# A two-layer decoder on one core: the order and the banks of layer 0's tiles, and the seam between the layers

### What is the reference?

```python
x = _layernorm(x + _L0_attn_ref(x, ...))      # RWKV: xr = x + xx*time_mix_r, ...; scan; (attn*g) @ W_o.T; norm
x = _layernorm(x + _L0_xattn_ref(x, ctx, ...))  # 16 heads of 64: softmax(q k^T * scale + masks) v, @ Wo.T + bo
x = _layernorm(x + _L0_ffn_ref(x, ...))       # 2 shared and 16 routed experts, gelu, the 4 best per token
x = _layernorm(x + _L1_attn_ref(x, ...))      # Mamba-2: in_proj, conv, scan, rms norm * norm_w, out_proj
x = _layernorm(x + _L1_xattn_ref(x, ctx, ...))  # mLSTM with stabilised gates
x = _layernorm(x + _L1_ffn_ref(x, ...))       # binarised weights, gelu
```

### What does the change do?

It has these parts. In the rwkv stage, the two `y` projections are given banks 6 and 7 in place of the ring's next; the first half of the keys of sequence 0 is computed ahead of `y` of sequence 1, and the rest of them behind it; VectorE makes the low parts `cTl` ahead of `rwkv_out(1)`. In the attn stage, ScalarE's copies of the first two transposed weight tiles (`attn_pt` at n = 3 and 4) stand ahead of the exponentials. `route2(0)` goes from the end of VectorE's attn loop to the start of its moe stage, behind `turned_low(1, m)`. The mixes of the next turn's inputs, before in two blocks of ten operations (at e = 4 and 10), are spread one by one over e = 2 to 16. At the seam, ScalarE copies `zTa` between the two `ln_3` steps of the last turn, and the scaling of `wout` by `norm_w` (`-.nw`, four operations) moves behind `1.dt.1` in `ACT_ORDER`.

```diff
@@ -113,10 +113,10 @@
     3.ztc.1 3.up.1.6 3.up.1.4 3.up.1.0 3.up.1.2 3.down.1""")
 
 ACT_ORDER = steps("""
-    -.arow -.nw 0.load.0 0.load.1 0.in.0.2 -.al.0 0.in.0.0 -.al.1 0.zg.1.2 -.tr.0.1.4 0.zg.0.2 0.conv.0.2 0.dt.0
+    0.in.0.2 -.arow -.al.0 0.in.0.0 -.al.1 0.zg.1.2 -.tr.0.1.4 0.zg.0.2 0.conv.0.2 0.dt.0
     0.in.1.4 0.conv.0.0 -.tr.0.0.0 0.in.0.4 0.zg.1.0 0.conv.1.4 0.in.1.2 0.conv.0.4 0.zg.0.0 1.load.0 0.conv.1.2
     0.in.1.0 0.dt.1 0.decay.0.0 0.decay.0.3 0.decay.0.2 0.conv.1.0 1.dt.0 0.decay.0.1 -.tr.0.1.0 1.load.1
-    -.tr.0.0.4 0.decay.1.0 1.dt.1 0.sq.0.2 0.sq.0.0 0.decay.1.3 0.rms.0 1.in.0.4 0.ln4.0 1.in.0.2 1.zg.0.0
+    -.tr.0.0.4 0.decay.1.0 1.dt.1 -.nw 0.sq.0.2 0.sq.0.0 0.decay.1.3 0.rms.0 1.in.0.4 0.ln4.0 1.in.0.2 1.zg.0.0
     1.conv.0.4 0.decay.1.2 0.ztb.0 1.in.0.0 1.zg.0.2 1.conv.0.2 1.conv.0.0 0.gates.0 0.sq.1.2 2.load.0
     0.decay.1.1 1.decay.0.0 1.decay.0.1 0.sq.1.0 1.decay.0.2 1.in.1.4 0.rms.1 0.cell.0.0 1.conv.1.4 1.in.1.0
     0.ln4.1 0.nrm.0 0.read.0.0 0.cell.0.1 1.decay.0.3 1.in.1.2 1.sq.0.0 1.conv.1.0 0.ztb.1 1.zg.1.0 0.read.0.1
@@ -762,11 +762,23 @@
                     if u == len(RUNITS) + 1:
                         if g == 0:
                             eng.wait_ge(*pe.at("W_o"))
-                        rowproj(0, "y", wo, carve_r(0)["ag"], [("ag", 0)])
+                        rowproj(0, "y", wo, carve_r(0)["ag"], [("ag", 0)], 6)
                     if u >= 3 and u % 2:
                         rwkv_mix(*RUNITS[u - 3][0:2])
-                rowproj(1, "y", wo, carve_r(1)["ag"], [("ag", 1)])
                 pe.stage("attn")
+
+                def keys(s, m0, m1):
+                    if g == 0:
+                        colproj(s, "K", wkk, cT[s], [("cT", s)], m0, m1)
+                    else:
+                        colproj3(s, "K", wkh, cTh[s], [("cTl", s), ("halfk",)], m1, m0)
+
+                if g == 0:
+                    eng.wait_ge(*pe.at("wkv"))
+                    eng.wait_ge(*pe.at("rows"))
+                keys(0, 0, 4)
+                rowproj(1, "y", wo, carve_r(1)["ag"], [("ag", 1)], 7)
+                keys(0, 4, AM)
 
                 def queries(s, m0, m1, b=None):
                     if g == 0:
@@ -776,12 +788,8 @@
                         colproj3(s, "Q", wqh, z1h[s], [("zT1", s, "out"), ("halfq",)], m1, m0, b)
 
                 for s in range(NS):
-                    if g == 0:
-                        eng.wait_ge(*pe.at("wkv"))
-                        eng.wait_ge(*pe.at("rows"))
-                        colproj(s, "K", wkk, cT[s], [("cT", s)], 0, AM)
-                    else:
-                        colproj3(s, "K", wkh, cTh[s], [("cTl", s), ("halfk",)], AM)
+                    if s:
+                        keys(s, 0, AM)
                     if s == NS - 1:
                         for s_ in range(NS):
                             mask_bias(s_)
@@ -1203,9 +1211,11 @@
                         moe_in(0)
                     if n < 2:
                         queries(1, 4 + 2 * n)
+                    if n in (3, 4):
+                        attn_pt(n - 3, *UNITS[n - 3])
                     if n < len(UNITS):
                         attn_exp(n, *UNITS[n])
-                    if 0 <= n - 3 < len(UNITS):
+                    if 2 <= n - 3 < len(UNITS):
                         attn_pt(n - 3, *UNITS[n - 3])
                     if n == ROUTE0 + 1:
                         gates(0)
@@ -1228,8 +1238,13 @@
                             if e == 12:
                                 gates(1)
                 nc.scalar.preload_act_table_set("natural_log_exp_and_others")
-                for s in range(NS):
-                    ln_rstd(s, "ln_3", TT)
+                ln_rstd(0, "ln_3", TT)
+                if g == TURNS - 1:
+                    act.turn = TURNS
+                    for s in range(NS):
+                        evict(("zTa", s), flat(xT[s]))
+                    act.turn = g
+                ln_rstd(1, "ln_3", TT)
             act.turn = None
 
             def softplus(s, key, x, e, l):
@@ -1408,18 +1423,18 @@
             v.stage("ready")
             V_.memset(tick[:, :], 0.0).then_inc(*v.up())
 
-            def mixes(s):
-                r = carve_r(s)
-                xx, xr, xk, xv, xg = (r[n] for n in ("xx", "xr", "xk", "xv", "xg"))
-                x = xT[s]
+            def shifted(s):
+                xx, x = carve_r(s)["xx"], xT[s]
                 V_.tensor_tensor(xx[:, :, 1:T], x[:, :, 0:T - 1], x[:, :, 1:T], ALU.subtract).then_inc(*v.up())
                 V_.tensor_tensor(xx[:, :, 0:1], x[:, :, 1:2], x[:, :, 0:1], ALU.subtract).then_inc(*v.up())
-                eng.wait_ge(*v.own())
-                for i, (n, dst) in enumerate((("r", xr), ("v", xv), ("k", xk), ("g", xg))):
-                    for k in range(KC):
-                        V_.scalar_tensor_tensor(dst[:, k, :], xx[:, k, :], mix[:, i, k:k + 1], x[:, k, :],
-                                                  ALU.mult, ALU.add).then_inc(
-                            *v.up(("mixed", s, i) if v.turn is None and k == KC - 1 else None))
+
+            def mixed(s, i):
+                r = carve_r(s)
+                dst = r[("xr", "xv", "xk", "xg")[i]]
+                eng.wait_ge(*v.own())
+                for k in range(KC):
+                    V_.scalar_tensor_tensor(dst[:, k, :], r["xx"][:, k, :], mix[:, i, k:k + 1], xT[s][:, k, :],
+                                              ALU.mult, ALU.add).then_inc(*v.up(("mixed", s, i) if k and v.turn is None else None))
 
             def rwkv_evict(s):
                 x = carve_r(s)
@@ -1610,7 +1625,9 @@
 
             for s in range(NS):
                 eng.wait_ge(*v.at("first", s))
-                mixes(s)
+                shifted(s)
+                for i in range(4):
+                    mixed(s, i)
                 v.mark(("mixed_x", s))
             V_.memset(t1e[:, :, :], 0.0).then_inc(*v.up())
             eng.wait_ge(*v.at("powers"))
@@ -1630,11 +1647,11 @@
                     rwkv_heads(u)
                     if u == 5:
                         rwkv_out(0)
-                rwkv_out(1)
                 for s in range(NS) if g else ():
                     eng.wait_ge(*v.at("cTh", s))
                     V_.tensor_tensor(cTh[s][:, 1], cT[s][:, :, :], cTh[s][:, 0], ALU.subtract).then_inc(
                         *v.up(("cTl", s)))
+                rwkv_out(1)
                 if g == 0:
                     eng.wait_ge(*v.at("rows"))
                     eng.wait_ge(*v.at("W_o"))
@@ -1688,14 +1705,13 @@
                         ln_apply(0, "ln_2", z2[0], z2[0], ("z2", 0))
                     if n == ROUTE0:
                         route(0)
-                    if n == ROUTE0 + 2:
-                        route2(0)
                 v.stage("moe")
                 for s in range(NS):
                     for e in range(0, NE, 2):
                         if e == 0 and s == 0:
                             for m in range(6, AM, 2):
                                 turned_low(1, m)
+                            route2(0)
                         if e == 0:
                             eng.wait_ge(*v.at("shared", s))
                             V_.tensor_tensor(z[s][:, :, :], psv(("shared", s)).rearrange("p (t c) -> p t c", t=TT),
@@ -1703,12 +1719,15 @@
                         else:
                             for j in range(2):
                                 gated(s, e + j)
-                        if s == 1 and e in (4, 10) and g < TURNS - 1:
-
-                            s_ = (4, 10).index(e)
-                            eng.wait_ge(*v.at("xT", s_))
-                            mixes(s_)
-                            v.mark(("mixed_x", s_))
+                        if s == 1 and 2 <= e < 18 and g < TURNS - 1:
+
+                            s_, i = (e // 2 - 1) // 4, (e // 2 - 1) % 4
+                            if i == 0:
+                                eng.wait_ge(*v.at("xT", s_))
+                                shifted(s_)
+                            mixed(s_, i)
+                            if i == 3:
+                                v.mark(("mixed_x", s_))
                         if s == 0:
                             if e == 0:
                                 eng.wait_ge(*v.at("halfo" if g else "halfq"))
```

### Where does the old version spend its time?

One profiled execution on the slowest core, in us unless ns is written; L12 is line 12 of the kernel. 1 busy time (PEld: TensorE's weight loads), 2 busy tenths in 40 slices (PEclk: granted clock), 3 DMA queues, 4 the chain that ended last, 5 costly groups with the idle time before them and its releaser, 6 DMA issues.

```text
span 1233.2 us, 22854 instructions
## 1 busy us (share of the span) xinstructions
PE 1159.6 (94%) x8404; PEld 961.0 (78%) x8404; DVE 824.4 (67%) x2625; ACT 646.1 (52%) x1363; POOL 154.1 (12%) x189
## 2 busy tenths in 40 slices
PE   7899999999999989999989999988999999999996
PEld 6668887767888767888876788876787878888874
DVE  6725568755657773567874665687788778697663
ACT  3246542246632325554224754276676776958662
POOL 5799506000000000000000000010000000000000
PEclk9999999999999998999999999989988899998998
DMA  9100000100000100000010201120000000001000
GB/s 341 79 18 1 1 2 1 52 18 2 2 1 1 52 19 1 2 1 1 18 36 1 72 2 44 44 69 1 1 18 9 27 10 26 1 27 35 15 12 17
DMA packets 21388, 33.27 MB, mean 27 GB/s; under 512 B 11424, under 2 KB 12192, under 8 KB 20128
## 3 DMA queue, kind: packets, MB, share of 16 engines
q1 hardware_dynamic: 21280, 31.82, 7.7%
HBM read 27.62 MB, written 4.19 MB: 26 GB/s over the span
## 4 chain that ended last, share of the span: by engine, by line
PE 77%; DVE 14%; ACT 6%; issue 2%; DMA 0%; DVEq 0%; SPq 0%; ACTq 0%
PE ps L491 41%; PE ps L747 7%; PE ps L643 4%; PE ps L635 2%; PE ps L633 2%; PE ps L661 2%; PE ps L660 2%; DVE z L1607 2%; DVE arena L1420 2%; DVE arena L1804 2%; PE ps L659 2%; PE ps L599 1%; PE ps L740 1%; PE ps L899 1%; PE ps L506 1%
## 5 line engine op out<-in xcount | busy, mean ns | idle before, releaser
L491 PE MATMUL ps<-wts,arena 128*128 128x256 f32 (+2 forms) x1008 | 198.5, 353 | 17.6 <-DVE arena L1464 6.6
L491 PEld LDWEIGHTS ps<-wts,arena 128*128 128x128 f32 (+1 forms) x1008 | 151.3, 152 | 55.1 <-DVE arena L1464 7.7
L491 PE MATMUL ps<-arena,wts 128*128 128x256 f16 (+1 forms) x1344 | 184.3, 291 | 6.0 <-DVE arena L1420 6.0
L491 PEld LDWEIGHTS ps<-arena,wts 128*128 128x128 f16 (+1 forms) x1344 | 150.5, 113 | 32.5 <-DVE arena L1420 6.0
L1607 DVE SCALAR_TENSOR_TENSOR z<-ps,small,z 128x256 f32<-128x256 f32 x256 | 123.8, 484 | 41.4 <-PE ps L747 26.9
L747 PE MATMUL ps<-wts,pq 128*128 128x256 f32 x512 | 122.3, 384 | 4.8 <-DVE z L1607 4.8
L1218 ACT ACTIVATE pq<-ps 128x512 f32<-128x512 f32 x72 | 43.0, 597 | 149.8 <-PE ps L491 149.4
L1492 DVE CUSTOM_DVE_ANT_0 pq<-ps,mb 128x128 f32<-128x128 f32 x128 | 36.8, 287 | 114.6 <-PE ps L635 113.9
L747 PEld LDWEIGHTS ps<-wts,pq 128*128 128x128 f32 x512 | 93.6, 192 | 17.3 <-issue 3.1
L1088 ACT ACTIVATE arena<-ps 128x512 f32<-128x512 f32 (+2 forms) x112 | 63.8, 580 | 63.1 <-PE ps L491 46.9
L1284 ACT ACT_TABLE_LOAD x70 | 89.8, 1283 | 1.2
(11 more groups left out here) (286 smaller groups left out, 2374.6 us busy)
## 6 DMA issues: line engine op xcount, KB each, us to landing
cT<-in_cT SPq DMA_DIRECT2D x16, 256.0 KB, 2.8
wts<-in_up SPq DMA_DIRECT2D x1, 2304.0 KB, 18.5
wts<-in_down SPq DMA_DIRECT2D x1, 2304.0 KB, 24.0
xT<-in_xT SPq DMA_DIRECT2D x8, 256.0 KB, 4.2
xin<-in_x SPq DMA_DIRECT2D x8, 256.0 KB, 2.9
xmid<-xin SPq DMA_DIRECT2D x8, 256.0 KB, 2.0
wts<-in_w SPq DMA_DIRECT2D x2, 1024.0 KB, 4.8
wts<-in_c SPq DMA_DIRECT2D x16, 128.0 KB, 3.0
```

What stands on the lines that cost most here:

```text
L491: ins = mm(out_, l, r, start=(n == 0), stop=(n == len(pairs) - 1))
```

### What were the times without the change?

| what | value |
| --- | --- |
| runs, us | 1233.08, 1243.38, 1250.18 (median 1243.38) |
| the profiled execution's own time, us | 1234.96 |
| its span, us | 1233.2 |
| granted TensorE clock, mean | 0.966 |
| TensorE matmuls (PE) busy | 1159.6 us, 94% |
| TensorE weight loads (PEld) busy | 961.0 us, 78% |
| VectorE (DVE) busy | 824.4 us, 67% |
| ScalarE (ACT) busy | 646.1 us, 52% |
| TensorE's share of the chain that ended last | 77% (DVE 14%, ACT 6%) |
| turns of layer 0 end near, us | 203, 409, 608, 801 |
| layer 1 (807 to 1233.2 us): PE busy, granted clock | 401.9 us, 0.93 |

### What did the forecast say?

TensorE was taken to bound the kernel: pauses of 20 us over four turns, 4.8 us at the mixes and 4.8 us at the seam made 30 us; less a quarter, 23 us, from 1243.4 to 1220 us (1205 to 1237).

### What happened to the run time?

New time over old: 0.9706, so faster.

The changed kernel takes 1204.01 us (median of 6 runs, 1196.4 to 1208.56) against 1238.66 us for the kernel before (6 runs). The ratio is 0.9706, with a 95% interval of 0.9647 to 0.9764.

What follows compares the result with a forecast made beforehand.

Steps and rivals of the forecast that it cites:

- a denser TensorE is granted a lower clock: Layer 1, as a danger only: a clock 3% lower over its 402 busy us would add 12 us.
- About a quarter returns: Whole kernel: of 30 us of removed pauses about a quarter comes back as waits elsewhere, so 23 us remain.
- The seam, 4.8 us: Between layers 0 and 1: TensorE's wait for ScalarE's copy of the turned inputs goes, a gain of 4.8 us.
- The mixes, the routing and the copies: Layer 0 pauses removed: mixes 4.8 us in total; routing 2.1 us and attention-weight copies 0.8 us in each of four turns.
- The strongest way to the other side: VectorE, late at each turn's end, gives all pauses back, and a lower clock in layer 1 adds 12 us: 1255 us.

### Why the prediction missed

It forecast 1220 us (1205 to 1237), 23 us less than the 1243.4 us of the first three runs; the kernel took 1204.0 us. The direction was right, and the size too small. Of the 16 us between the two, 4.7 us are no fault of the mechanism: the kernel before came out at 1238.7 us over six runs. The fall itself was 34.7 us between the medians and 34.3 us between the profiled executions.

- **The main cause.** TensorE bounds the kernel, and the change took 36.6 us out of layer 0 without taking a matmul away: 23.7 us of pauses, and 12.9 us of busy time, of which 11.9 us are stretches at half clock that stood right behind such pauses. (The seam gave 0.7 us, and layer 1 took 2.9 us more.) With parts put back one at a time, layer 0 grew by 10.3 us (projections' banks and keys), 8.7 us (routing), 10.1 us (mixes in blocks) and 17.1 us (first copies of the attention weights, 14.1 us of it busy time at half clock), without the 0.5 to 1.5 us that each had lost before anything edited had run. The idle time of the four adds up to 25.1 us, near the 23.7 us; the whole does not add up, since the stretches at half clock differ from execution to execution.
- **The step that failed: the clock, put at nothing.** The forecast summed idle times only, and let the clock enter only as a danger, "a denser TensorE is granted a lower clock". The runs showed the opposite in layer 0: the clock fell to half behind some pauses, 11.9 us lost in the kernel before and none in the changed one. All nine such stretches in the layer 0 of the eight profiles (both kernels and six with one edit each) begin within 1.5 us of the end of a pause of 1.3 to 2.9 us that the change removes, and the three kernels whose layer 0 has no pause of 0.9 us behind its first matmul have none. The row of the pauses cannot show this, for the time lost behind a pause counts as busy. The mean of a group did show it: the expert products of 203 to 409 us, which begin behind a pause of 2.84 us, took 393 ns each in the kernel before, and 381 ns without the first 7 us, as in the changed kernel.
- **The two levels.** The Trainium skill, in "TensorE: Matmul & The Clock Gate", section "Part 1: The HAM clock gate", names two states of TensorE's clock for a core that works alone, 1.2 and 2.4 GHz. The traces agree: in windows of 1 us the clock is 0.5 or 1.0, with other values only at the edges of a stretch, and matmuls of one shape take 0.60 or 1.06 us for four.
- **"About a quarter returns".** The forecast took a quarter off its 30 us for waits that would come up elsewhere. The pauses that it counted for layer 0 came to about 25 us before that deduction, and the measured fall is 23.7 us. Waits did come up (1.6 us before the attention scores, 1.4 us before the RWKV value products, 0.8 us at the last attention norm), but they were made good by a wait that the forecast left out without a reason: the first output projection waited 5.7 us in four turns for a ring bank that the last RWKV score tile held. The row names VectorE, which reads that tile, and the change leaves VectorE's work there alone; a bank of its own ended the wait. That these two nearly cancel is luck.
- **The seam, 4.8 us.** The forecast counted the whole pause before TensorE reads ScalarE's copy of layer 1's input as gain. This term was wrong by nearly all of it. The copy's pause went (4.81 to 0.25 us), a wait for VectorE's scales of 3.50 us took its place, and eight matmuls behind that took 3.62 us in place of 1.89 us. From the transposes to layer 1's first sum it took 23.7 us before, 23.0 us after, and 23.9 us with the old order put back. VectorE works 9.0 us without a break from the last expert result to those scales, and nothing in the change shortens that. With the waiting step moved behind 1.7 us of other work the stretch stayed at 23.3 us.
- **The mixes, the routing and the copies.** These terms held: the expert products' waits fell from 4.8 to 0.7 us, the waits at the last transposes of the attention output from 7.2 us to the 0.8 us named above, and those at the transposes of the attention weights from 7.0 to 4.1 us (forecast: 3.2 us less). The forecast put most of the mixes' 4.8 us into turn 1; 2.8 us of it stood at the end of turn 0, which changes nothing in the sum. The Trainium skill, in "Perfetto Trace Analysis", section "Optimizing Scalar/DVE Operations", says that where ScalarE or VectorE is not saturated but causes bubbles on other engines, breaking up instructions may let work finish sooner. No instruction is broken up here, but a block of them is: VectorE is busy for 67% before and 69% after, does the same ten operations a sequence, and with them in blocks again layer 0 was 10.1 us longer.
- **The strongest way to the other side**, VectorE late at a turn's end and a lower clock in layer 1 (together to 1255 us), did not come: the last expert product of turn 0 waits 0.70 us, and the next turn's first projections follow without a pause. Layer 1 was granted 0.93 against 0.94, and took 412.0 us from its first sum against 409.1 us, but in the kernels with single parts put back the same stretch took 410.9 to 417.0 us: the 2.9 us are within that spread.

How much of the gain is the clock in any single run stays open, for the 12.9 us are from one execution of each kernel. Runs of the kernel before at a mean clock of 0.966 to 0.967 took 1232.6 to 1236.4 us, and runs of the changed one at 0.967 took 1207.4 to 1208.6 us; that is 24 to 29 us at one clock. The rest of the difference of the medians comes with the changed kernel's higher clocks, up to 0.978.

### What carries over to other kernels?

On a kernel that TensorE bounds, price a pause by its length, and then look at the matmuls behind it: where the same shape takes nearly twice as long, the pause costs more than its idle row says, and removing it gives that back too. When a wait is taken away on one engine, follow the next engine's row to the next thing that TensorE needs; if that row has no gap (VectorE's 9.0 us at the seam), the wait only moves. A wait "for" an engine can be a wait for a bank, and then the tile's bank, not the engine's work, is what to change.

### What did the runs show of the hardware that was not expected?

Pauses as short as 1.30 us were followed by half-clock stretches of 14 and 17 us, a loss of 6.8 to 8.5 us each, while the same pause of 1.30 us in turn 0 of the kernel before had none behind it, nor had four turns of pauses of up to 1.5 us around the output projections when their old banks and order were put back. Which pause is followed by one, no run here shows. The place changed from execution to execution (turn 2 in the kernel before, turns 0 and 3 with ScalarE's first two copies of the attention weights put back alone), and with it the time: the four runs with these copies put back took 1202.9 to 1220.4 us, in the order of their mean clocks from 0.974 to 0.960.
